# Chunk stage of a language-model tower: convolution taps on units of four batches, residual rows of odd batches added by VectorE, thirteen token buffers, and k made once

**Trace summary.** One profiled execution on the slowest core, in us unless ns is written; L12 is line 12 of the kernel. 1 busy time (PEld: TensorE's weight loads), 2 busy tenths in 40 slices (PEclk: granted clock), 3 DMA queues, 4 the chain that ended last, 5 costly groups with the idle time before them and its releaser, 6 DMA issues.

```text
span 1137.1 us, 16941 instructions
## 1 busy us (share of the span) xinstructions
PE 910.7 (80%) x5320; PEld 717.3 (63%) x5320; DVE 668.4 (59%) x2176; ACT 512.4 (45%) x1249; POOL 533.9 (47%) x461
## 2 busy tenths in 40 slices
PE   5999488999999999999999966666666675766751
PEld 4888355666668887788888855545545554544540
DVE  6777487999848779799988973333232222232210
ACT  4112355766556557677777643323222332232320
POOL 3121755666100000122222216787787877877773
PEclk9999599999999999999999987888787888796786
DMA  6101454333100000022222256777777776877763
GB/s 216 38 37 55 130 165 124 104 94 93 39 1 11 1 2 1 28 99 85 84 85 85 84 182 125 156 146 147 143 156 146 144 142 133 144 155 129 146 131 37
DMA packets 66259, 114.38 MB, mean 101 GB/s; under 512 B 8256, under 2 KB 45760, under 8 KB 66176
## 3 DMA queue, kind: packets, MB, share of 16 engines
q0 software_dynamic: 29776, 55.07, 26.7%
q1 hardware_dynamic: 36400, 58.30, 15.6%
HBM read 73.10 MB, written 40.24 MB: 100 GB/s over the span
## 4 chain that ended last, share of the span: by engine, by line
PE 36%; issue 18%; POOL 18%; DVE 7%; DMA 6%; ACT 4%; POOLq 1%; DVEq 0%; ACTq 0%
POOL out_rows L711 9%; POOL z L700 8%; PE m_ps_B L935 8%; PE m_ps_A L946 5%; DVE m_arena L1352 4%; PE m_ps_B L779 4%; DMA out_rows<-z,scatter_idx 3%; PE m_ps_A L738 3%; PE m_ps_B L918 3%; PE m_ps_B L789 2%; PE m_ps_B L790 2%; DVE m_arena L1398 2%; DMA m_arena<-code_table,idx 1%; ACT m_arena L1217 1%; PE m_ps_A L871 1%
## 5 line engine op out<-in xcount | busy, mean ns | idle before, releaser
L711 POOL DMA_INDIRECT out_rows<-z,scatter_idx x128 | 205.0, 1602 | 66.2 <-issue 46.8
L1594 DVE TENSOR_TENSOR z<-m_ps_B,z 128x256 f32<-128x256 f32 x64 | 27.2, 425 | 301.6 <-PE m_ps_B L1018 290.4
L1003 PE MATMUL m_ps_A<-const,z 128*128 128x128 f32 x256 | 53.9, 347 | 140.5 <-DMA z<-token_rows,gather_idx 140.4
L700 POOL DMA_INDIRECT z<-token_rows,gather_idx x128 | 137.8, 1076 | 43.8 <-issue 38.8
L1018 PE MATMUL m_ps_B<-z 128*128 128x256 f32 x512 | 153.9, 454 | 0.7 <-ACT z L1253 0.7
L1367 DVE SCALAR_TENSOR_TENSOR m_arena<-m_arena,bw_dw 128x232 f32<-128x232 f32 x384 | 144.9, 453 | 13.4 <-ACT m_arena L1130 13.4
L648 POOL DMA_INDIRECT m_arena<-code_table,idx x64 | 112.1, 1752 | 65.7 <-PE m_ps_B L790 47.0
L1018 PEld LDWEIGHTS m_ps_B<-z 128*128 128x128 f32 x512 | 120.2, 239 | 30.6 <-ACT z L1253 7.3
L1253 ACT ACTIVATE z<-m_ps_A 128x512 f32<-128x512 f32 x64 | 38.2, 597 | 211.7 <-PE m_ps_A L1003 211.6
L1003 PEld LDWEIGHTS m_ps_A<-const,z 128*128 128x128 f32 x256 | 34.8, 172 | 148.6 <-DMA z<-token_rows,gather_idx 148.1
L662 POOL TENSOR_SCALAR m_arena<-m_arena 128x4 f32<-128x4 f32 x16 | 3.7, 228 | 211.3 <-DVE m_arena L1448 211.3
(11 more groups left out here) (178 smaller groups left out, 1993.3 us busy)
## 6 DMA issues: line engine op xcount, KB each, us to landing
z<-in_experts SPq DMA_DIRECT2D x64, 384.0 KB, 4.1
token_rows<-m_arena SPq DMA_DIRECT2D x16, 648.0 KB, 3.6
out_rows<-m_arena SPq DMA_DIRECT2D x16, 512.0 KB, 4.7
code_table<-z SPq DMA_DIRECT2D x16, 256.0 KB, 2.0
z<-in_codes_T SPq DMA_DIRECT2D x4, 512.0 KB, 7.5
z<-token_rows,gather_idx POOLq DMA_INDIRECT x128, 4.2
out_rows<-z,scatter_idx POOLq DMA_INDIRECT x128
z<-in_tok_W SPq DMA_DIRECT2D x4, 256.0 KB, 5.2
```

The source lines that it names most:

```text
L700: nc.gpsimd.indirect_dma_start(ex[s % X_RING][:, hf, :], None, k.token_rows[:, :], bass.IndirectOffsetOnAxis(ap=k.gather_idx[:, s, hf:hf + ...
L711: nc.gpsimd.indirect_dma_start(out[:, :], bass.IndirectOffsetOnAxis(ap=k.scatter_idx[:, s, hf:hf + 1], axis=0), ey[s % Y_RING][:, hf, :], ...
L1003: mm = nc.tensor.transpose(ex_ps[s % 2][:, h * CAP + hf * P:h * CAP + (hf + 1) * P], ex[s % X_RING][:, hf, h * P:(h + 1) * P], k.ident)
```

**Starting point.**

| what | value |
|---|---|
| time, median of 3 executions | 1133.09 us (1132.51 to 1134.69) |
| profiled execution | 1138.92 us; its span 1137.1 us |
| busy share of the span: TensorE (PE) / VectorE (DVE) / ScalarE (ACT) / GpSimd (POOL) | 80% / 59% / 45% / 47% |
| chunk stage: first gather; first spectrum; first group of scores, which ends it | 117.5; 122.7; 325.4 us after the span's start |
| two pairs of batches, from a spectrum at 205.08 to the same one at 226.66 us | 21.6 us |
| idle time of TensorE before the spectrum at 173.18 us, ended by the DMA of the token rows | 3.87 us |
| mean granted TensorE clock: 100 to 160 us; 160 to 200 us; 200 to 480 us | 0.72; 0.96; 1.00 |

**Computes.**

```
chunks = x.reshape(B, nc, 64, D)                       # B=32, nc=4, D=256
Xh     = rfft(chunks, axis=2)                          # 33 bins: 4 low, 29 high
A_low  = block_causal_attention(X_low.real / X_low.imag)  # 16 query heads, 4 key/value heads of 64
y      = depthwise causal conv of 7 taps over the 29 high bins (real and imaginary part)
H      = gelu(y) @ pw.T                                # 256x256 for each part
g      = sigmoid(chunks.mean(axis=2) @ gate_w.T)
A_high = H * g + X_high
Y      = irfft(concat([alpha*A_low + (1-alpha)*X_low, A_high]))
out    = hidden + Y ...  then layer norm, routing, experts
```

**Change tried.** Taps are made on units: unit 0 is pair 0, units 1 to 7 two pairs each (464 columns), unit 8 is pair 15. For this the spectrum runs eight batches ahead, and the token ring has 13 buffers, two of which lie in the place of `att` and three in the place of the q, k and v weights; the second tap buffer lies in the place of the o weights. So q, k and v are loaded after batch 25 has left the ring, and o after the GELU of pair 14. Odd batches have no identity matmul in the inverse: VectorE adds the token rows to the PSUM result and writes `z` (`add_rows`), where ScalarE copied it before. k has each head once (query heads are reordered on the host so that both halves of the partitions still find their k head), and the values product is four matmuls of 512 columns for eight of 256. What is cut from the diff is names of semaphores, places in memory, and the waits that follow from them.

```diff
-    RING, LANE = 8, 32
-    BATCHES, PAIRS = B, B // 2
+    RING, LANE = 13, 32
+    BATCHES, PAIRS, UNITS = B, B // 2, B // 4 + 1
...
-        q_w, k_w, v_w = (weights.take(DH, n) for n in (NH * HD, NKV * 2 * HD, NKV * HD))
+        q_w, k_w, v_w = (weights.take(DH, n) for n in (NH * HD, NKV * HD, NKV * HD))
...
-        tokens = [chunk.take(2, 2 * D) for _ in range(RING)]
-        high = [chunk.take(DH, 2, 2, 4, PAD + HIGH) for _ in range(2)]
-        conv = [chunk.take(DH, 2, 8, HIGH) for _ in range(2)]
+        tokens = [chunk.take(2, 2 * D) for _ in range(8)]
+        in_att = [Area(k.att, i * 4 * D).take(2, 2 * D) for i in range(2)]
+        in_weights = [Area(arena, i * 4 * D).take(2, 2 * D) for i in range(3)]
+        assert weights.at >= 3 * 4 * D and RING == 13 and BATCHES - 2 * RING == 6
+        tokens = tokens[4:] + in_att + tokens[:4] + in_weights
+        high = [chunk.take(DH, 2, 4, 4, PAD + HIGH) for _ in range(2)]
+        conv = [chunk.take(DH, 2, 16, HIGH)]
+        conv.append(Area(k.o_w.rearrange("p c n -> p (c n)")).take(DH, 2, 16, HIGH))
...
+        def place(s):
+
+            unit = (s // 2 + 1) // 2
+            return unit, s - 2 * twos(unit)[0]
+
+        def z_done(eng, s):
+            if s >= 0:
+                eng.wait_ge(z_odd if s % 2 else z_even, s // 2 + 1)
...
             sp.wait_ge(dft_done, 8)
-            for w, name in ((q_w, "q_T"), (k_w, "k_T"), (v_w, "v_T"), (o_w, "o_T")):
-                sp.dma_start(w[:, :, :], d[name].rearrange("(c p) n -> p c n", p=P)).then_inc(k.c_loaded, 16)
             for w, name in ((k.route, "route_T"), (k.shared, "shared_T"), (k.down, "down_T")):
                 sp.dma_start(w[:, :, :], d[name].rearrange("(c p) n -> p c n", p=P)).then_inc(k.d_loaded, 16)
             sp.dma_start(k.bias[:, :], d["e_bias"].partition_broadcast(P)).then_inc(k.d_loaded, 16)
+            z_done(sp, BATCHES - 7)
+            for w, name in ((q_w, "q_T"), (k_w, "k_T"), (v_w, "v_T")):
+                sp.dma_start(w[:, :, :], d[name].rearrange("(c p) n -> p c n", p=P)).then_inc(k.c_loaded, 16)
+            need(sp, gelu_done, PAIRS - 2)
+            sp.dma_start(o_w[:, :, :], d["o_T"].rearrange("(c p) n -> p c n", p=P)).then_inc(o_loaded, 16)
...
-                    pool.wait_ge(back_mm, s - RING + 1)
+                    if (s - RING) % 2 == 0:
+                        pool.wait_ge(back_mm, s - RING + 1)
+                    else:
+                        z_done(pool, s - RING)
...
-                need(pe, z_done, s - 2)
-                nc.tensor.matmul(back_ps[:, s % 2, :], k.idft_high[:, :], mix[s % 2][:, :], start=True, stop=False)
-                nc.tensor.matmul(back_ps[:, s % 2, :].rearrange("p (t n) -> p t n", t=2), k.ident,
-                                 tokens[s % RING][:, :, D:2 * D], start=False, stop=True).then_inc(back_mm, 1)
+                z_done(pe, s - 2)
+                mm = nc.tensor.matmul(back_ps[:, s % 2, :], k.idft_high[:, :], mix[s % 2][:, :], start=True, stop=s % 2 == 1)
+                if s % 2 == 0:
+                    mm = nc.tensor.matmul(back_ps[:, 0, :].rearrange("p (t n) -> p t n", t=2), k.ident,
+                                          tokens[s % RING][:, :, D:2 * D], start=False, stop=True)
+                mm.then_inc(back_mm, 1)
...
-                pe.wait_ge(k.c_loaded, 16 * 4)
+                pe.wait_ge(k.c_loaded, 16 * 3)
...
-                for j in range(NKV):
+                for jj in range(NKV // 2):
                     for c in range(DH):
-                        nc.tensor.matmul(psA[:, 2, j * P:(j + 1) * P], k_w[:, c, j * P:(j + 1) * P],
+                        nc.tensor.matmul(psA[:, 2, jj * P:(jj + 1) * P], k_w[:, c, jj * P:(jj + 1) * P],
                                          k.low_T[:, c, g * P:(g + 1) * P], start=c == 0, stop=c == DH - 1)
...
-                        for half in range(2):
-                            j = 2 * jj + half
-                            mm = nc.tensor.matmul(psA[parity * HD:(parity + 1) * HD, jj, half * 2 * P:(half + 1) * 2 * P],
-                                                  v[g % 2][:, j * HD:(j + 1) * HD],
-                                                  probT[:, 2 * jj + parity, 2 * half:2 * half + 2, :].rearrange("p i n -> p (i n)"),
-                                                  start=True, stop=True)
+                        j = 2 * jj + parity
+                        mm = nc.tensor.matmul(psA[parity * HD:(parity + 1) * HD, jj, :], v[g % 2][:, j * HD:(j + 1) * HD],
+                                              probT[:, j, :, :].rearrange("p i n -> p (i n)"), start=True, stop=True)
...
+                pe.wait_ge(o_loaded, 16)
...
-            for s in range(4):
+            for s in range(6):
                 spectrum(s)
                 if s == 1:
                     gate_up(0)
             gate_turn(0)
             gate_turn(1)
+            spectrum(6)
+            spectrum(7)
             for pair in range(PAIRS):
                 s = 2 * pair
-                spectrum(s + 4)
+                spectrum(s + 8)
+                if pair % 2 == 1:
+                    inverse(s - 1)
+                    spectrum(s + 9)
                 mixing(s)
                 if pair == PAIRS - 2:
                     q_product(0)
-                spectrum(s + 5)
-                inverse(s - 1)
                 if pair % 2 == 0:
+                    spectrum(s + 9)
+                    inverse(s - 1)
                     gate_up(pair // 2 + 1)
...
-            def tap0(pair):
-                if pair >= PAIRS:
+            def tap0(unit):
+                if unit >= UNITS:
                     return
-                act.wait_ge(high_copied, 2 * pair + 2)
-                need(act, gelu_done, pair - 2)
+                first, end = twos(unit)
+                n = 2 * (end - first)
+                act.wait_ge(high_copied, 2 * end)
+                if unit >= 2:
+                    need(act, gelu_done, twos(unit - 2)[1] - 1)
                 for c in range(DH):
                     for r in range(2):
-                        last = nc.scalar.activation(conv[pair % 2][:, c, r, :, :],
-                                                    high[pair % 2][:, c, r, :, :, 0:HIGH].rearrange("p u q l -> p (u q) l"),
-                                                    ACT.Copy, scale=dw[:, r, c, 0:1])
-                last.then_inc(first_tap, 1)
+                        nc.scalar.activation(conv[unit % 2][:, c, r, 0:4 * n, :],
+                                             high[unit % 2][:, c, r, 0:n, :, 0:HIGH].rearrange("p u q l -> p (u q) l"),
+                                             ACT.Copy, scale=dw[:, r, c, 0:1]).then_inc(first_tap, 1)
...
-            for pair in range(2):
-                for u in range(2):
-                    unpack(2 * pair + u)
-                tap0(pair)
+            for s in range(2):
+                unpack(s)
+            tap0(0)
+            for s in range(2, 6):
+                unpack(s)
+            tap0(1)
             gate_tanh(0)
             gelu(0)
             for c in range(2):
                 gate_copy(c)
+            unpack(6)
+            unpack(7)
             for pair in range(PAIRS):
                 s = 2 * pair
-                unpack(s + 4)
-                unpack(s + 5)
-                tap0(pair + 2)
+                unpack(s + 8)
+                unpack(s + 9)
                 if pair % 2 == 0:
+                    tap0(pair // 2 + 2)
                     gate_tanh(pair // 2 + 1)
-                keep(s - 1)
+                else:
+                    gelu(pair + 1)
...
                 if pair == PAIRS - 1:
                     low_scale(0)
                 gate_copy(s + 2)
-                gelu(pair + 1)
-                gate_copy(s + 3)
-                keep(s)
+                if pair % 2 == 1:
+                    gate_copy(s + 3)
+                    keep(s)
+                else:
+                    keep(s)
+                    gate_copy(s + 3)
+                    gelu(pair + 1)
...
-            def convolve(pair, marks, taps):
-
-                if pair >= PAIRS:
+            def convolve(unit, marks, steps):
+
+                if unit >= UNITS:
                     return
-                par = pair % 2
-                if taps[0] == 1:
-                    dve.wait_ge(first_tap, pair + 1)
-                for tap in taps:
-                    for g in range(4):
-                        c, r = divmod(g, 2)
-                        if tap > 1:
-                            ch.reach(marks[g])
-                        acc = conv[par][:, c, r, :, :]
-                        ins = nc.vector.scalar_tensor_tensor(
-                            out=acc, in0=high[par][:, c, r, :, :, tap:tap + HIGH].rearrange("p u q l -> p (u q) l"),
-                            scalar=dw[:, r, c, tap:tap + 1], in1=acc, op0=ALU.mult, op1=ALU.add)
-                        if tap == TAPS - 1 and g == 3:
```

(127 more changed lines are left out.)

**Forecast.** TensorE was taken to set the end, VectorE close behind. Savings of 20.9 + 4 less 4, 5 and 2 gave 14 us, with fewer, longer instructions about 16 us less: 1117 us, range 1106 to 1128.

**Effect.** The kernel now needs 0.62% more time.

The changed kernel takes 1142.3 us (median of 13 executions, 1137.65 to 1148.16) against 1134.47 us for the kernel before, timed beside it (1131.43 to 1142.69). The ratio is 1.0062, with a 95% interval of 1.0037 to 1.0087: about 0.6%, or 7 to 8 us, slower. The forecast was 1117 us. The profiled execution has a span of 1142.2 us.

The account below looks back on a forecast made before the run.

Parts of the forecast that it names:

- The attention: In the attention, TensorE saves half of the k product, 1.78 us in each of eight groups, 7.1 us as summed.
- The identity matmuls, 13.8 us: In the chunk stage, TensorE drops the identity matmul of 16 odd batches, 0.86 us each, all on the path.
- a tight VectorE: In the chunk stage, VectorE at about 9.5 us a pair barely follows TensorE's 10.0; 4 us taken off the gain.
- VectorE as the limit: Strongest way to a slower kernel: VectorE's waiting additions exceed 11 us a pair, about 1139 us; slower given 0.07.
- The price of a tap: On VectorE in the chunk stage, a tap of 464 columns was put at 0.62 us.
- The start: Chunk stage's start: nine spectra before the first mixing; second pair's mixing 10 us later, some 5 back, 5 us lost.
- The wait for token rows, about 4 us: TensorE's idle wait near 165 us for a spectrum's token rows should go, with 13 buffers and big weight loads moved.
- The late q, k and v weights, 2 us: These weights arrive late for their first product, which costs 2 us more.

**Why the prediction was wrong.**

It forecast 16 us less and the kernel became about 8 us slower (1142.3 us against 1134.47, ratio 1.0062 with an interval of 1.0037 to 1.0087). The main cause: the change needs the spectra further ahead and the convolution in larger pieces. The start of the chunk stage so became 21.8 us longer, and in the steady part a loop through ScalarE's order held the time at 22.0 us for two pairs, where it had been 21.6, so that the matmuls taken away gave nothing back there. When ScalarE's first taps (the first of the convolution's seven) alone were moved to another place in its order, two pairs took 20.45 us, the chunk stage ended 9.3 us earlier, and the loss was gone (ratio 1.0004, 0.9961 to 1.0047).

- **The attention: right.** The prediction gave the halved k product 7.1 us. With that part alone (and the values product in four matmuls) the kernel took 0.9943 of the time before (0.9908 to 0.9978), and the attention was 6.7 us shorter from the first scores to the routing.
- **The identity matmuls, 13.8 us: this step failed.** The prediction put the identity matmuls of the 16 odd batches wholly on the path. They did go: TensorE's busy time from 200 to 240 us fell from 39.4 to 34.9 of 40 us. But the prediction let two pairs fall from 21.6 to about 20 us, less 4 us in all for a tight VectorE, and weighed only TensorE and VectorE. From the fourth to the twelfth pair's mixing the kernel took 88.1 us for 86.8. ScalarE, busy 27.1 of 40 us before and 22.7 after, set the pace all the same. In its fixed order it made the first taps of four batches between an unpack and the tanh; TensorE's gate transposes and inverse waited for the tanh, ScalarE's GELU and next unpack for the inverse, and the next spectrum for that unpack. TensorE's wait behind the tanh rose from 1.1 to 7.3 us in 88 us. With the first taps moved it was 1.1 us again, and two pairs took 20.45 us.
- **VectorE as the limit, at over 11 us a pair and about 1139 us, the strongest counter-case: the time nearly right, the engine wrong.** The price of a tap was right: 0.625 us for 464 columns where 0.62 was forecast. But VectorE was idle 33.2 us from 150 to 300 us, waiting for the mixing, and the stage became faster when it got its first taps later. The 11 us a pair came by way of ScalarE, so that the counter-case's time is luck.
- **The start: part of the mechanism right, the size off by two.** The second pair's mixing was forecast 10 us later, with some 5 us coming back from spectra already made; it came 21.8 us later. Nine spectra in place of five stand ahead of the first mixing, as forecast. Each cost 3.15 us, 2.10 at the lower clock (0.50 granted) and 1.05 for ScalarE's copy, not the 1.1 us of the steady part: 12.6 us for four. Not forecast were 2.8 us more of waiting for the sixth spectrum's token rows, 0.8 us for ScalarE's longer first taps, and the 5.6 us between the first and the second pair's mixing, of which 3.8 went when the first taps were moved. With two spectra fewer ahead, the first mixing came 6.1 us sooner than with the first taps moved alone. That run's total, 1149.93 us, says nothing of the start, as a wait for VectorE's gate made two pairs take 24.1 us in it. What came back at the end, 7.0 us from the twelfth pair's mixing to the first scores, is a little more than forecast.
- **The wait for token rows, about 4 us: it went and came back elsewhere.** The wait of 3.87 us at 173 us is gone, and from the second to the fourth pair's mixing the kernel takes 5.2 us less, but the sixth spectrum, now needed in the start, waits 3.83 us for its rows. Two lines of the changed kernel's timelines, of GpSimd and of VectorE, show what ran while these rows were late:

```profile
133.16 7.11 POOL L669 DMA_INDIRECT att<-code_table,idx  x1 [0.30 <-issue]
```

```profile
130.41 8.99 DVE L1405 SCALAR_TENSOR_TENSOR m_arena<-m_arena,bw_dw 128x232 f32<-128x232 f32 x24 [11.90 <-ACT m_arena L1159]
```

  The gather, one of those that bring in the token rows and that take 1.01 us in the lines just behind it, is under way for 7.11 us, and ends at 140.27 us, 0.9 us after the last of VectorE's 24 taps in a row. In the kernel before, a gather of 11.19 us ended 0.9 us after 36 taps in a row, for a batch that nobody waited for yet: the long gather stood in the trace before the change already. The Trainium skill, SBUF — State Buffer, "SBUF: two separate sides", says that a VectorE instruction with two inputs in SBUF and a GpSimd instruction that reads SBUF exclude each other on a shared port; the two traces agree in so far as the gather ends just behind VectorE's taps, and the wait spans the whole row of them; but no run here took the taps away to show that they are the cause.
- **The late q, k and v weights, 2 us: about right.** In the changed kernel the first q product waited 1.38 us for the last of them.
- **Not seen at all:** the addition of the last batch stands in VectorE's order ahead of the first row maximum. It held the first group of the attention; TensorE stood idle 3.92 us, fell to the lower clock, and the next q product took 6.38 us for 3.81. With the addition moved behind two row maxima the first group was 3.2 us shorter.

The sum that the runs bear out, from the first spectrum to the routing: 21.8 us lost in the start, 11.0 given back in the rest of the chunk stage, 3.0 lost in the first group of the attention, 5.8 won in the others: 8.0 us slower. No run shortened the start and left the steady part as it was, so the start's share of the 8.0 us is read from the traces and not from a run's time.

**What to carry to other kernels.**

When the busiest engine of a loop gets less work, walk once round the in-order programs of all engines with the new order of calls, the lightly busy ones too: an engine at 57% set the pace here, because four instructions, 2.4 us together, that nobody needed at once stood between two that others waited for. A deeper lead or a larger unit is paid in the start, at the start's own prices, which were three times the steady ones for a spectrum. Put an instruction that waits for the end of one stage behind what the next stage needs first.

**What the runs showed of the hardware.**

- TensorE's granted clock fell after short idle times. After 3.92 us idle it was 0.50, which is 1.2 GHz, from 344.5 to 349 us in the changed kernel, and a q product took 6.38 us; with the first taps moved, the same q product took 5.32 us after the same idle time. In the run with the spectra six batches ahead, after 2.61 us idle, a spectrum of 1.14 us took 2.10, at 0.50 from 189.8 to 191.8 us. In the run with the last addition moved, after 1.36 us idle, the clock was 1.00 and the q product took 3.81 us.
- A gather issued by GpSimd while VectorE ran taps without a pause took until 0.9 us after the last tap, 7.11 and 11.19 us where other gathers took 1.01.
